# Three layer norms applied by ScalarE instead of VectorE in a two-block adaLN kernel

### What does this kernel compute?

```python
def _layernorm(x, axis=-1, eps=1e-05):
    m = jnp.mean(x, axis=axis, keepdims=True)
    v = jnp.var(x, axis=axis, keepdims=True)
    return (x - m) / jnp.sqrt(v + eps)
...
h = _layernorm(x) * (1 + ca) + sa
x = x + ga * _L0_attn_ref(h, ...)      # RMS norm, projections, linear scan, output projection
h = _layernorm(x) * (1 + cb) + sb
x = x + gb * _L0_ffn_ref(h, ...)       # token shift, r and k projections, relu squared
...
h = _layernorm(x) * (1 + ca) + sa
x = x + ga * _L1_attn_ref(h, ...)      # causal attention, 16 heads of 8
h = _layernorm(x) * (1 + cb) + sb
x = x + gb * _L1_ffn_ref(h, ...)
```

### What was edited?

For the norms n = 1, 2, 3 the result is computed as rstd * x + shift with shift = -mean * rstd. GpSimd makes the negated mean (before the power) and the shift (after it); ScalarE applies both with one activation per tile, at the end of the exponential's part of the slots in which VectorE did it. The norm n = 0 stays as it was.

```diff
+        below = [sb(f"below{n}", [P, NT]) for n in range(4)]
+        shift = [sb(f"shift{n}", [P, NT]) for n in range(4)]
...
@@ GpSimd, inv_std(n, b)
                 pool.wait_ge(s[f"ln{n}_rs"], 2 * b + 1)
                 stand_alone(pool, b)
+                if n > 0:
+                    nc.gpsimd.tensor_scalar(below[n][:, :], mean_var[n][:, :, 0], -1.0, None,
+                                            ALU.mult).then_inc(s[f"ln{n}_below"], 1)
                 nc.gpsimd.tensor_tensor(rstd[n][:, :], var_eps[n][:, :], neg_half[:, :],
                                         ALU.pow).then_inc(s[f"ln{n}_rs"], 1)
+                if n > 0:
+                    pool.wait_ge(s[f"ln{n}_rs"], 2 * b + 2)
+                    stand_alone(pool, b)
+                    pool.wait_ge(s[f"ln{n}_below"], b + 1)
+                    stand_alone(pool, b)
+                    nc.gpsimd.tensor_tensor(shift[n][:, :], below[n][:, :], rstd[n][:, :],
+                                            ALU.mult).then_inc(s[f"ln{n}_shift"], 1)
@@ ScalarE
+            def normalize(n, b, src, half):
+
+                act.wait_ge(s[f"ln{n}_shift"], b + 1)
+                for t in range(2 * half, 2 * half + 2):
+                    nc.scalar.activation(x_hat[n][:, t], src[:, t], ACT.Identity, scale=rstd[n][:, t:t + 1],
+                                         bias=shift[n][:, t:t + 1]).then_inc(s[f"ln{n}_hat"], 1)
@@ ScalarE, stage(b, q, T), behind the exponential
+                for n, (src, start) in enumerate(((x1, T_HAT1), (x2, T_HAT2), (x3, T_HAT3))):
+                    if T in (start, start + 1):
+                        normalize(n + 1, b, src, T - start)
@@ VectorE, stage(b, q, T)
                     start = (T_HAT0, T_HAT1, T_HAT2, T_HAT3)[n]
-                    if T in (start, start + 1):
+                    if n == 0 and T in (start, start + 1):
                         normalize(n, b, src, T - start)
```

More of the change, by code:

```diff
@@ L229, in build @@
         mod_loaded gb1_loaded x_loaded
-        ln0_stat ln0_mv ln0_rs ln0_hat ln1_stat ln1_mv ln1_rs ln1_hat
+        ln1_below ln2_below ln3_below ln1_shift ln2_shift ln3_shift ln0_stat ln0_mv ln0_rs ln0_hat ln1_stat ln1_mv ln1_rs ln1_hat
         ln2_stat ln2_mv ln2_rs ln2_hat ln3_stat ln3_mv ln3_rs ln3_hat
```

### Where does the old version spend its time?

How to read it: one execution, slowest core, us unless ns; L and a number is a source line. 1 busy time by engine, 2 the same in 40 slices (tenths; PEclk the granted TensorE clock), 3 DMA queues, 4 the chain that set the end, 5 groups by cost and what they waited for, 6 DMA issues and landing times.

```text
span 620.7 us, 13191 instructions
## 1 busy us (share of the span) xinstructions
PE 525.2 (85%) x4540; PEld 334.5 (54%) x4540; DVE 395.3 (64%) x1002; ACT 307.8 (50%) x563; POOL 243.5 (39%) x377
## 2 busy tenths in 40 slices
PE   7678677876998799879888999889988995899985
PEld 5566354343655455546545565545565654566564
DVE  6455437765777587757857686868676863677422
ACT  0021402463666366636564467536764674467731
POOL 4345604551555175515544354444543340220211
PEclk9899886677999799889989799989998999899999
DMA  4200250053005201430027002610160017000000
GB/s 120 69 18 0 60 118 23 18 130 53 23 19 134 52 25 35 121 67 23 4 75 145 13 12 64 138 25 20 46 143 15 2 48 145 12 2 24 3 22 17
DMA packets 39230, 32.32 MB, mean 52 GB/s; under 512 B 5621, under 2 KB 37878, under 8 KB 39166
## 3 DMA queue, kind: packets, MB, share of 16 engines
q1 hardware_dynamic: 39166, 31.49, 21.8%
HBM read 19.43 MB, written 11.56 MB: 50 GB/s over the span
## 4 chain that ended last, share of the span: by engine, by line
PE 45%; DVE 16%; DMA 13%; SPq 9%; issue 9%; ACT 4%; POOL 3%; DVEq 0%; POOLq 0%; ACTq 0%
PE pv_bank L826 10%; SPq L301 9%; DMA k_stack<-k_parts 8%; PE row_bank L762 8%; PE col_bank L793 6%; PE end L721 4%; DVE max_block L1056 4%; PE front L721 3%; DMA k_parts<-qk_part 3%; DVE stats L1014 3%; PE row_bank L768 2%; PE col_bank L799 2%; PE front L715 2%; DVE ffn_out L1032 2%; PE front L907 2%
## 5 line engine op out<-in xcount | busy, mean ns | idle before, releaser
L639 ACT ACTIVATE probs<-col_bank 128x512 f32<-128x512 f32 x320 | 186.9, 594 | 125.7 <-PE col_bank L799 120.4
L762 PE MATMUL row_bank<-k_stack,q_stack 96*128 96x384 bf16 (+3 forms) x512 | 131.3, 319 | 44.1 <-DMA k_stack<-k_parts 31.3
L1053 DVE TENSOR_REDUCE row_max<-row_bank 128x1 f32<-128x512 f32 x128 | 86.9, 687 | 116.4 <-PE row_bank L768 115.2
L793 PE MATMUL col_bank<-q_stack,k_stack 102*128 102x128 bf16 (+3 forms) x512 | 127.8, 311 | 10.1 <-ACT probs L639 10.0
L1056 DVE TENSOR_REDUCE max_block<-row_bank 128x4 f32<-128x512 f32 x128 | 86.8, 683 | 31.0 <-PE row_bank L768 30.8
L762 PEld LDWEIGHTS row_bank<-k_stack,q_stack 96*128 96x128 bf16 x512 | 43.6, 100 | 96.7 <-issue 28.6
L826 PE MATMUL pv_bank<-probs,v_aug 128*32 128x256 f32 (+2 forms) x1536 | 90.8, 374 | 0.0
L768 PE MATMUL row_bank<-mask_row,identb 128*128 128x256 bf16 (+1 forms) x320 | 84.5, 264 | 0.0
L799 PE MATMUL col_bank<-mask_col,identb 128*128 128x256 bf16 (+1 forms) x320 | 82.7, 259 | 0.0
L793 PEld LDWEIGHTS col_bank<-q_stack,k_stack 102*128 102x128 bf16 x512 | 49.4, 100 | 38.6 <-ACT probs L639 16.7
L826 PEld LDWEIGHTS pv_bank<-probs,v_aug 128*32 128x32 f32 x1536 | 45.8, 116 | 42.3 <-issue 26.1
(11 more groups left out here) (156 smaller groups left out, 777.2 us busy)
## 6 DMA issues: line engine op xcount, KB each, us to landing
k_stack<-k_parts SPq DMA_DIRECT2D x16, 384.0 KB
q_parts<-qk_part SPq DMA_DIRECT2D x8, 384.0 KB, 2.6
q_stack<-q_parts SPq DMA_DIRECT2D x16, 192.0 KB
k_parts<-qk_part SPq DMA_DIRECT2D x8, 384.0 KB, 3.9
mod<-mod_rows SPq DMA_DIRECT2D x8, 320.0 KB, 3.2
x_in<-in_L_attn_x SPq DMA_DIRECT2D x8, 256.0 KB, 2.7
q_stack<-q_parts SPq DMA_DIRECT2D x16, 128.0 KB
k_parts<-qk_part SPq DMA_DIRECT2D x8, 256.0 KB, 4.9
```

The lines of the kernel that those rows point to most:

```text
L639: nc.scalar.activation(probs[:, g % 2, k], col_bank[k % 2][:, :], ACT.Exp)\
L762: pe.matmul(dst[:, c0:c0 + P * (tile + 1)], q_stack[0:KA, q, t, P * tile:P * (tile + 1)], k_stack[0:KA, q, 2 * t + half, 0:P * (tile + 1)] ...
L793: pe.matmul(dst[:, c0:c0 + L - P * tile], k_stack[0:KB, q, 2 * t + half, P * tile:P * (tile + 1)], q_stack[0:KB, q, t, P * tile:L], start= ...
L1053: nc.vector.tensor_reduce(dst[:, k, 3:4], src[:, :], AX_X, ALU.max)\
```

### What were the times without the change?

| | before |
|---|---|
| median of 3 runs | 622.95 us (621.05 to 623.68) |
| the profiled execution's own time | 622.52 us |
| its span | 620.7 us |
| TensorE matmuls busy | 525.2 us (85%) |
| VectorE busy | 395.3 us (64%) |
| ScalarE busy | 307.8 us (50%) |
| GpSimd busy | 243.5 us (39%) |

### What was predicted before the run?

TensorE was taken to set the pace, VectorE close behind. From 622.95 us, 5 us came off for VectorE's relief, 2.4 us were added for the late turns and 1 us for the ends: 621.4 us, range 614 to 630 us.

### Faster or slower?

Slower: a run takes 0.99% more time than it did.

| | before | after |
|---|---|---|
| median | 623.55 us (621.05 to 626.81, 10 runs) | 629.52 us (626.11 to 631.83, 10 runs) |
| ratio | | 1.0099 (1.0073 to 1.0125) |
| span of the profiled execution | 620.7 us | 628.5 us |
| TensorE matmuls busy | 525.2 us | 524.6 us |
| VectorE busy | 395.3 us | 371.0 us |

The account below looks back on a forecast made before the run.

Parts of the forecast that it names:

- My one sentence on the other side: ScalarE hands its exponentials back 1 us late per batch, VectorE's freed time is idle: about 629 us; slower by over 0.5%: 0.27.
- What VectorE's relief is worth: 96 normalizations, 28 us, leave VectorE; the chain holds about 6.7 us of this line, 5 us counted back.
- What an activation costs: On ScalarE, 96 added activations of 128 columns at an estimated 0.35 us each, 34 us in all, mostly in idle time.
- The second norm's turn: Its second pair stands behind an exponential, so TensorE starts the turns 0.3 us late; 2.4 us over eight batches.
- The third and fourth norm: These two norms have a slot between them and their turns; no loss was counted for them in the loop.
- The ends: In the first and last batch the 0.4 us later shift and the slower activations are bare: about 1 us in total.
- The rival, GpSimd's longer chain: Rival of the run with VectorE applying scale and shift: GpSimd's longer chain is what costs, near 629.5 us; no chance given.

### Why was the prediction wrong?

I forecast 621.4 us (614 to 630), a small gain, from 622.95; measured was 629.52 us, a ratio of 1.0099 (1.0073 to 1.0125). The time fell inside the range but on the other side. My one sentence on the other side gave 629 us: ScalarE, held in order, would hand its exponentials on 1 us late in every batch. Its direction is what happened. That its number fits is luck: the exponentials were late in five of eight batches, by about 0.6 us, and more was lost where TensorE waited for the normalized tiles.

The main cause is the place of the added work in ScalarE's queue, and above all that of the second norm's application. Its second pair of tiles stands behind an exponential, takes 0.87 us, and TensorE's transposes of the result are next in line. In the loop TensorE waited 0.50 us there and lost 0.66 us against the kernel before. With this application moved one slot earlier, into time in which ScalarE is idle, and nothing else changed, the kernel took 623.70 us, ratio 1.0005 (0.9979 to 1.0032), which takes back 5.8 us; these turns of the second norm came 5.1 us earlier in sum. All other losses of the change remain in that run: TensorE stood without a matmul for 5.6 us more than before (101.1 against 95.5 us), and its matmuls were busy for 5.6 us less (519.6 against 525.2 us), at a mean granted clock of 0.941 over its runs against 0.924. What raised the clock is not shown.

- **What VectorE's relief is worth.** I counted 5 us, from 6.7 us of VectorE's normalizing on the chain that ended last. This term stays open. With VectorE computing one column in 128 and ScalarE not loaded, the kernel took 622.31 us, ratio 0.9974 (0.9945 to 1.0003), so 1.6 us, but that relieved VectorE of 5.5 us of busy time only, where the change took 24.3 us off it. In the changed kernel three turns, in the second and third batch, began earlier than before, 2.2 us in all; with the second norm moved one slot earlier, six did, 4.1 us in all. TensorE's waits for VectorE's maxima did not shrink (18.5 us before, 18.3 us after for the largest group).
- **What an activation costs.** I estimated 0.35 us for 128 columns; 0.484 us was measured, and 0.87 us for a pair instead of 0.7 us. I had scaled down the 0.78 us of a 512-column activation too far: between the two sizes a column costs 0.77 ns, so an estimated 0.39 us do not shrink with the columns. The Trainium skill, on the page "ScalarE: Activation LUTs", section "What ACT_TABLE_LOAD costs", gives 186 ns + 0.833 ns per column, 93 ns more for each per-partition operand and 93 ns of overlap back to back; for two operands and 128 columns that makes an estimate of 479 ns alone and 865 ns for two. By that rule, the trace agrees (482 ns median; 861 to 893 ns for a pair, median 867 ns).
- **The second norm's turn.** The mechanism was right, the size only by luck: I put 0.3 us a batch and 2.4 us in all. Batches 2 to 7 lost 3.2 us and the first 1.0 us, and the second batch gained 1.8 us, which again makes 2.4 us. And I did not see that the placing itself, not the engine, was what could be changed.
- **The third and fourth norm.** "The other two norms have a slot between them and their turns" was the step that failed: it put their cost in the loop at nothing, and about 6 us were measured. The third norm's pairs held up an exponential and TensorE lost about 0.6 us in each of five batches (3.0 us). The fourth norm's turns lost 0.23 us five times and 0.48 and 1.72 us in the two batches before the last, with a second pair behind an exponential again (3.4 us). Putting the exponential ahead of the third norm's pairs did not help (630.34 us): ScalarE had no free time in that stretch, and the wait moved from the score unit to the transposes.
- **The ends.** I put 1 us; the chains of the first and last batch in which nothing else runs lost 1.0, 1.0 and 0.88 us, with GpSimd's two operations 0.48 us of each and the activations (1.65 us for four tiles against 1.11 to 1.24 us on VectorE) the rest. With the first and last batch back on VectorE the kernel took 627.49 us, 2.0 us less than the changed one by the medians.
- **The rival, GpSimd's longer chain.** With VectorE applying scale and shift, so that only this part of the change was left, the kernel took 628.17 us, ratio 1.0064 (1.0030 to 1.0097); taken alone that looks like two thirds of the loss. But there VectorE waited for the shift in the loop, and its maxima were late. In the changed kernel ScalarE waited for the shift at the third norm in four batches of the loop, by about 0.2 us. Without the shift it took 628.44 us, 1.1 us less than the changed kernel: the second norm's turns waited as long (0.50 us), and the exponentials behind the third norm's pairs cost TensorE 0.23 us in place of 0.45 us. The costs of the two parts don't add up.
- **What came back.** The listed losses sum to 10.2 us (second norm 2.4, third norm 0.6, the exponentials behind its pairs 3.0, fourth norm 4.2), the medians lie 6.0 us apart. TensorE's mean granted clock was 0.939 in the changed kernel's runs and 0.924 before, and among the runs of the kernel before 0.01 of it goes with 3.3 us, so this is worth an estimated 5 us; I had no such term. In the two profiled executions it does not show as matmul time: in two turns of the loop the same 1,012 matmuls were busy for 113.0 us instead of 117.7 us, but all matmuls for 524.6 us instead of 525.2 us. How the two fit together stays open.

### What carries over to other kernels?

When work moves to another engine, find its neighbours in that engine's queue, not the engine's busy share: what stands ahead of it, what it holds up, and who is next in line for its result. If the consumer follows at once, place it one slot earlier, where the engine idles; if the engine has no gap in the stretch, exchanging the order may only move the wait, as it did here. Cost small pieces by a row of their own size, since a 128-column activation took 0.48 us where a 512-column one took 0.78 us, and test the relief and the burden in separate runs, since their costs need not add up. If a run is to show what relieving an engine is worth, look up in its trace how much it relieves: one column took VectorE 266 ns where 128 took 339 ns. And set the clocks beside the times: two kernels that are level at clocks of 0.924 and 0.941 do not wait equally long.

### What did the runs show of the hardware?

- The granted clock moved with the kernel: 0.924 on average before, 0.939 in the changed kernel, in which TensorE waits more, and 0.941 with the second norm moved one slot earlier. Where VectorE's scan set the pace, the 2.4 GHz level won nothing: 2.21 us from the scan to TensorE's next unit at either level. A score matmul of 96x512 took 0.39 us at the 2.4 GHz level and 0.61 to 0.63 us at the 1.2 GHz level in the same trace. Half-clock stretches fell at other places in each run, so a lag of a few tenths of a microsecond between two traces is to be read unit by unit, not from the span. Whether the waits raised the clock was not tested.
- GpSimd's power on 128x4 took 1.04 us and its product 0.20 us, so the two added operations, 0.23 and 0.20 us, lengthened the chain from the variance to the last factor from 1.35 to 1.83 us where nothing else ran, by 0.48 us, waits included; in the loop it was 0.5 to 0.7 us.
